# Leaving out eight filler matmuls between two stages of a convolution and attention kernel

### What does this kernel compute?

```python
x = x + _L0_conv_ref(_gn(x), L0_conv_W, L0_conv_b)
x = x + _L1_conv_ref(_gn(x), L1_conv_weight, L1_conv_bias)
x = x + _L2_conv_ref(_gn(x), L2_conv_w_qkv, L2_conv_w_lin, L2_conv_b_lin, 16)
x = x + _L3_conv_ref(_gn(x), L3_conv_w_qkv, L3_conv_w_lin, L3_conv_b_lin, 16)

# inside an attention layer (n = 1024 tokens, c = 256 channels)
qkv = (xt @ w_qkv.T).reshape(b, n, n_heads, 3 * d_head)
q, k = _rope(q), _rope(k)
q = softmax(q, axis=-1) * scale
k = softmax(k, axis=-2)
context = einsum('bnhd,bnhe->bnde', k, v)
o = einsum('bnhd,bnde->bnhe', q, context)
out = einsum('bchw,oc->bohw', o_reshaped, w_lin) + b_lin
```

### What does the change do?

One call is left out of TensorE's list. The other calls of `keep_clock`, and the wait ahead of the one that goes, stay as they are.

```diff
             pointwise(0)
             pe.wait_ge(ts_done[1], B)
-            keep_clock(8)
```

### What does the profiler show before the change?

How to read it: one execution, slowest core, us unless ns; L and a number is a source line. 1 busy time by engine, 2 the same in 40 slices (tenths; PEclk the granted TensorE clock), 3 DMA queues, 4 the chain that set the end, 5 groups by cost and what they waited for, 6 DMA issues and landing times.

```text
span 267.1 us, 7448 instructions; the slowest of 8 cores (265.7 to 267.1 us)
## 1 busy us (share of the span) xinstructions
PE 239.4 (90%) x3154; PEld 145.3 (54%) x3154; DVE 219.4 (82%) x472; ACT 138.5 (52%) x231; POOL 150.0 (56%) x146
## 2 busy tenths in 40 slices
PE   0889999999999899999998499999985999989784
PEld 0347554454564757567483367585643576575452
DVE  2584968999997679999999968999998598999832
ACT  1022030167017658695682935685838286875840
POOL 9101016135371757768676547667776478697771
PEclk9999999998888888888888778888886889999999
DMA  6965360041000000000000000000010011010112
GB/s 159 294 166 110 110 199 0 0 104 56 0 0 2 2 1 4 4 0 2 2 2 0 0 4 0 2 2 4 2 39 0 2 43 40 2 42 3 41 42 79
DMA packets 5248, 10.45 MB, mean 39 GB/s; under 512 B 736, under 2 KB 2784, under 8 KB 5216
## 3 DMA queue, kind: packets, MB, share of 16 engines
q1 hardware_dynamic: 5216, 9.98, 12.8%
HBM read 7.88 MB, written 2.10 MB: 37 GB/s over the span
## 4 chain that ended last, share of the span: by engine, by line
PE 56%; DVE 15%; ACT 12%; issue 9%; POOL 3%; DMA 3%; SPq 0%; ACTq 0%; DVEq 0%; POOLq 0%
PE pair L290 19%; PE pair L280 10%; PE pair L329 8%; PE pair L304 6%; PE pair L248 6%; ACT C L427 5%; PE pair L317 4%; ACT V L417 4%; PE pair L255 3%; DMA XR<-xr 3%; ACT E L407 2%; DVE KT L647 2%; DVE total L632 1%; DVE x_bn L508 1%; DVE RA L618 1%
## 5 line engine op out<-in xcount | busy, mean ns | idle before, releaser
L290 PE MATMUL pair<-wq_sb,XN 128*128 128x512 f32 x128 | 69.0, 689 | 0.0
L427 ACT ACTIVATE C<-pair 32x512 f32<-32x512 f32 x64 | 40.5, 633 | 53.6 <-PE pair L304 53.0
L794 POOL TENSOR_TENSOR RA<-RA,RB 128x512 f32<-128x512 f32 x32 | 40.5, 1276 | 17.4 <-DVE RB L620 17.4
L799 POOL TENSOR_TENSOR RA<-RA,peak 128x512 f32<-128x512 f32 x32 | 34.0, 1063 | 19.5 <-DVE peak L628 19.5
L290 PEld LDWEIGHTS pair<-wq_sb,XN 128*128 128x128 f32 x128 | 26.4, 215 | 30.5 <-issue 29.0
L417 ACT ACTIVATE V<-VT 32x512 f32<-32x512 f32 x64 | 40.2, 628 | 1.1
L329 PE MATMUL pair<-o_sb,wl_sb 128*128 128x256 f32 x128 | 36.2, 432 | 1.6 <-ACT lin_sb L439 1.6
L379 ACT ACTIVATE XN<-X,norm 128x256 f32<-128x256 f32 (+1 forms) x36 | 21.8, 659 | 27.8 <-DVE norm L492 27.8
L255 PE MATMUL pair<-ones 128*128 128x512 f32 x50 | 26.7, 676 | 7.5 <-DMA XR<-xr 7.5
L329 PEld LDWEIGHTS pair<-o_sb,wl_sb 128*128 128x128 f32 x128 | 25.6, 211 | 8.0 <-ACT lin_sb L439 2.4
L407 ACT ACTIVATE E<-RA 128x512 f32<-128x512 f32 x32 | 20.2, 632 | 18.3 <-POOL RA L799 17.9
(11 more groups left out here) (63 smaller groups left out, 342.2 us busy)
## 6 DMA issues: line engine op xcount, KB each, us to landing
XR<-xr SPq DMA_DIRECT2D x8, 306.0 KB, 8.3
X<-x SPq DMA_DIRECT2D x4, 512.0 KB, 6.6
y<-lin_sb SPq DMA_DIRECT2D x7, 256.0 KB, 2.7
wq_sb<-wq SPq DMA_DIRECT2D x2, 768.0 KB, 5.0
w_sb<-w SPq DMA_DIRECT2D x1, 640.0 KB, 8.5
wl_sb<-wl SPq DMA_DIRECT2D x2, 256.0 KB, 5.5
w_sb<-w SPq DMA_DIRECT2D x1, 256.0 KB, 2.8
rope_sb<-rope SPq DMA_DIRECT2D x1, 256.0 KB, 5.7
```

The costliest lines, as they stand in the source:

```text
L290: last = pe.matmul(kv_pair[t.t][:, u * BANK:(u + 1) * BANK], XN[t.batch][:, k, t.j * C + u * P:t.j * C + (u + 1) * P], wq_sb[:, t.layer, k ...
L427: last = act.activation(C4[rows, cg].rearrange("p a e b -> p a b e"), CT[rows, :].rearrange("p (s b e) -> p b s e", s=S, b=TB), ACT.Copy, ...
L794: pool.tensor_tensor(ra, ra, RB[w][t.t % 2][:], ALU.add).then_inc(add_done[w], 1)
L799: pool.tensor_tensor(ra, ra, spread(peak, t, w), ALU.subtract).then_inc(sub_done[w], 1)
```

### How fast was the old version?

| what | value |
|---|---|
| median of 3 runs | 268.89 us (268.87 to 270.41) |
| time of the profiled execution | 269.03 us |
| its span on the slowest core | 267.1 us (cores: 265.7 to 267.1) |
| TensorE busy with matmuls | 239.4 us, 90% |
| VectorE busy | 219.4 us, 82% |
| GpSimd busy | 150.0 us, 56% |
| ScalarE busy | 138.5 us, 52% |
| mean granted TensorE clock | 0.872 to 0.878 on the 8 cores |
| all filler matmuls (L255) in the chain that ended last | 3.0% of the span |

### What did the forecast say?

It took the chain that ended last to lie on TensorE around the change, with kv of tile 0 then waiting for XN from ScalarE. Sum: -0.9 + 2.2 - 0.5 = +0.8 us, 269.7 us, range 267.8 to 271.4 us.

### Did it help?

New time over old: 1.0086, so slower.

The kernel without the eight fillers takes 272.09 us as the median of 14 runs, the kernel before 269.61 us over 14 runs beside it. The ratio is 1.0086, with a 95% interval of 1.0061 to 1.0112: about 2.3 us slower. So 2.1 us are common to all cores and some 0.5 us come from a wider spread between them. In some executions, whatever the kernel, the cores of a die show a lower granted clock and take some per cent longer (with eleven fillers two of four, 281.29 and 280.94 us), and averages and ratios here are made without them.

The account below looks back on a forecast made before the run.

Parts of the forecast that it names:

- The mechanism that it put first: TensorE ahead of kv of tile 0: some 5.9 us of idle time drops the granted clock, so kv starts at half speed.
- the gain: Filler ahead of kv of tile 0: of its 6.87 us only about 0.9 to 1.0 us are on the path; counted -0.9.
- the half speed: kv, perhaps q, of tile 0: 4 to 5 us at the 1.2 GHz level lose 2.0 to 2.5 us; counted +2.2.
- the credit for a later fall to 0.81: Clock from 62.3 us on: a pause delays the fall by 4 to 6 us, returning about 1 us; half counted, -0.5.
- passed on to the end: Behind kv of tile 0: little of the loss is absorbed, since TensorE works without a gap up to tile 0's context.
- The other side that it named: Half clock through kv, q and part of pointwise 1, fall to 0.81 unmoved: about 272 us, slower by over 1%, chance 0.11.

### Why was the prediction wrong?

The prediction was 269.7 us, +0.8 us, with a range up to 271.4 us. Measured were 272.09 us and a ratio of 1.0086, 2.3 us more. The mechanism that it put first is the right one; the sum came out at a third of the loss. Of the distance in absolute time 0.7 us is none of the change's: the sum started from 268.89 us, the median of 3 runs, and 14 runs of the kernel before gave 269.61 us. As a difference, the upper end of the range is +2.5 us, just above the measured one. That the ratio still lies within 1%, to which the prediction gave 0.84, is owed to that margin's width and not to the sum.

**The main cause.** Without the fillers TensorE is idle for 5.96 us while VectorE and ScalarE make the input of the first attention tile. In that time the granted clock falls to 0.50 of full speed, and kv of tile 0 starts at the 1.2 GHz level: from its start to that of q it takes 5.76 us in place of 3.43 us, as the mean of the eight cores, a loss of 2.33 us. With four fillers in place of eight, cores of one execution with the same idle time of 2.5 us and the same start of kv differed only in the clock; kv took 3.67 us where it held and 5.37 us where it fell, and those cores ended 1.5 us later. The cores whose clock held ended at 266.5 us, as the kernel before does (266.6 us). The Trainium skill, "TensorE: Matmul & The Clock Gate", section "Part 1: The HAM clock gate", says that the throttled state is the default and that activity releases it. By that, idle time on TensorE costs speed afterwards, and the traces agree.

**Right in kind, a little too large: the gain.** The prediction took 0.9 to 1.0 us of the filler's 6.87 us as being on the path. Measured were 0.74 us (mean start of kv, counted from pointwise 0, 14.03 to 13.29 us). The chain that it was read from puts the start of kv at 52.03 us, the timeline of the same core at 51.87 us, and that is the difference. Taking out one filler of eight alone gave the same 0.75 us at the start of kv with the clock held. So seven of the eight fillers ended before the input of kv was there, and one was too many. But such an early kv gains only 0.45 us by pointwise 1, which then waits for ScalarE to write its input (written at 56.68 us, start at 56.83 us).

**Right in kind and size: the half speed.** It forecast 2.0 to 2.5 us lost to a clock at 0.50; 2.33 us were measured. It fell on kv alone: q of tile 0 ran at full speed on all eight cores (1.72 us up to pointwise 1, 1.73 us before). The low stretch lasted 6.8 us on every core, on core 3 from about 49.8 to 56.6 us, but part of it passed while TensorE was idle, and only 3.1 to 5.6 us of it fell on work. The 5 us that the prediction took from another place of the trace were misread: its window began at 151.0 us, and the clock of that core had been at 0.50 since 149.9 us, 6.8 us in all, while on the seven other cores the same idle time left it at 0.50 for 3.4 us. That the size came out right is partly luck.

**Wrong, the step that failed: the credit for a later fall to 0.81.** It reckoned that a pause puts off the later fall of the clock to 0.81 by 4 to 6 us and counted -0.5 us for it. With the fillers gone the fall came at 59.3 to 62.4 us, on average at 61.0 us, where it had been at 60.5 us (60.2 to 60.9): 0.5 us later, while all the work had moved back by 1.6 us at that point (-0.74 + 2.33). So more of pointwise 1 ran at 0.81, not less: 8.05 us in place of 7.70 us, +0.35 us. From -0.5 to +0.35 is 0.85 us, over half of what was missing. Two shorter pauses show it on cores that never were at half speed in this part. With four fillers in place of eight, three cores kept the full clock through 2.5 us of idle time, and the fall came at 58.6 to 59.5 us. With 3.1 us of idle time first and three fillers behind it, it came at 57.7 to 58.3 us on all eight cores, three of which had kept the full clock. A pause brought it earlier there, the other way from what the prediction took. Nor does more work in front bring it earlier: with eleven fillers it came at 62.7 to 63.8 us on six cores, 2 to 3 us later than before. What sets it off stays open.

**Not counted: the slowest of eight.** The sum was made for one core. The clock comes back at a different point of kv on each core, and kv took 5.05 to 6.30 us up to q, where it had been 3.43 or 3.44 us on all. The same section of the Trainium skill says that the point of transition isn't tied to the kernel's start and varies between runs; the traces agree, as cores 3 and 5, in step to 0.01 us, got the clock back 1.8 us apart. The metric is the slowest core, and its span grew by 2.6 us where the mean grew by 2.1 us: 0.5 us more. That these 0.5 us come from the spread in kv is likely but not shown: in the profiled execution the core with the longest kv (6.30 us) had the shortest span, 267.5 us, and the slowest core had lost 3 us ahead of pointwise 0.

**Right in the main: passed on to the end.** The prediction took it that little behind kv takes up a delay. With eleven fillers kv was delayed by 2.53 us at full clock, and two executions took 2.1 and 2.9 us more. In the kernel without fillers the 1.94 us lost by tile 1 were 1.74 us at the end. But it isn't a rule: with the idle time first and three fillers behind it, five cores that stood 1.1 us behind the other three at tile 1 ended with them (266.9 and 266.8 us).

**The other side that it named.** It gave about 272 us for a half clock through kv, q and part of pointwise 1, with the fall to 0.81 coming when it came before. The number came true, and of the two conditions the second, nearly; the half clock ended within kv, so the agreement of the number is in part luck.

### What carries over to other kernels?

Filler matmuls that bridge a wait are worth what the engine would lose afterwards, not what they take; size them to end just when the input is there. One too many is paid for (the eighth held kv up by 0.75 of its 0.86 us here, of which 0.45 us were left at the next wait; three more cost 2.1 and 2.9 us), and too few risk a fall of the clock. Price such a gap for the slowest core of all, by start times of all cores and not of one, since whether and when the clock falls after a short idle time differs from core to core. A gain from an effect that the trace doesn't tie to the work should get no credit in the sum; the fall to 0.81 was credited with -0.5 us here and cost 0.35 us.

### What did the runs show of the hardware that was not expected?

- With seven fillers instead of eight, six of eight cores in the profiled execution had a mean granted clock of 0.961 to 0.979, and 38 of 40 cores in five of the seven executions were above 0.95, where none of the cores in 22 executions of the kernel before was above 0.883. The level of 0.81 that all cores of the other kernels came to between 57.7 and 63.8 us was absent on those six. Four and eleven fillers did not bring this about. The kernel was 2.8 us faster, of which about 0.5 us are explained by the earlier kv. What keeps the level away was not found, so the gain can't be counted on in another kernel. The fillers multiply ones by ones, and whether other data in them would change the fall to 0.81 was not tested.
- In the profiled execution with seven fillers cores 0 and 1 had 0.974 and 0.968 while cores 2 and 3 of the same die had 0.878 and 0.883. The Trainium skill, "TensorE: Matmul & The Clock Gate", section "Seeing it yourself", says that the peak-current limiter, with 13/16 of the clock (0.81), takes the whole die. The level agrees with the traces, the "whole die" does not here, and the measurement decides.
- A pause on TensorE was followed by an earlier fall to 0.81: at 57.7 to 58.3 us after 3.1 us of idle time, and at 58.6 to 59.5 us after 2.5 us on the cores that kept the full clock, against 60.2 to 60.9 us without a pause.
- The clock fell after an idle time of 2.5 us on five of eight cores, 0.2 to 1.4 us after work had begun again. The low stretch lasted 3.4 us on them (52.5 to 55.9 us on core 3), and about 6.8 us on all eight cores of the kernel without fillers, where TensorE stayed idle for another 1.2 to 3.7 us after the fall.
